# One page layout for all sixteen batches, and the shared experts ahead of the routed ones

**Profiler page.** The page is one execution under the profiler, slowest core; times in us unless marked ns, Lnnn a source line. Parts: engine busy times, 40 slices in busy tenths (PEclk is TensorE's granted clock), DMA queues, the critical chain, the costliest instruction groups (busy, mean ns, idle before and its releaser), DMA issues.

```text
span 602.0 us, 12676 instructions
## 1 busy us (share of the span) xinstructions
PE 447.6 (74%) x3204; PEld 364.4 (61%) x3204; DVE 473.2 (79%) x2424; ACT 376.9 (63%) x1090; POOL 390.5 (65%) x425
## 2 busy tenths in 40 slices
PE   2777888888878788752489999999999888888000
PEld 1545556555655455431378898889888888888000
DVE  6456888999898888976866668999999888888522
ACT  3466556555555555442279998888888988888000
POOL 3000577777777777777773047777777777777773
PEclk9987555565575655655579999999999999999655
DMA  6822344444434333333646567776777777774421
GB/s 176 268 67 89 114 142 136 138 137 136 137 137 137 114 100 127 134 130 133 211 124 169 146 169 184 191 183 185 186 194 187 202 204 201 191 200 122 119 62 39
DMA packets 98633, 90.64 MB, mean 151 GB/s; under 512 B 10560, under 2 KB 85312, under 8 KB 98560
## 3 DMA queue, kind: packets, MB, share of 16 engines
q1 hardware_dynamic: 85152, 64.26, 36.1%
q0 software_dynamic: 12288, 25.29, 15.0%
q10 hardware_dynamic: 1120, 0.28, 0.2%
HBM read 41.32 MB, written 48.46 MB: 149 GB/s over the span
## 4 chain that ended last, share of the span: by engine, by line
POOL 43%; issue 22%; PE 13%; ACT 9%; DVE 9%; ACTq 1%; DMA 1%; DVEq 1%; POOLq 0%
POOL pages L430 25%; POOL empty L463 8%; POOL p_t L463 7%; PE bank_s L1144 5%; PE bank_q L1144 3%; ACT d_now L482 3%; POOL rstd L420 2%; DVE xb L1074 2%; ACT gu_now L482 2%; ACT s_act L643 1%; PE bank_r L1144 1%; PE bank_o L1144 1%; DVE d_now L1062 1%; DVE h_t L1090 1%; ACT pxt L482 1%
## 5 line engine op out<-in xcount | busy, mean ns | idle before, releaser
L1144 PE MATMUL bank_s<-pxt,gu_now 128*128 128x64 f32 x1024 | 126.8, 278 | 16.6 <-ACT pxt L482 12.5
L1144 PEld LDWEIGHTS bank_s<-pxt,gu_now 128*128 128x128 f32 x1024 | 120.9, 194 | 24.1 <-ACT pxt L482 21.3
L463 POOL DMA_INDIRECT p_t<-results,place_i x96 | 91.4, 952 | 59.4 <-DMA results<-y_s 30.7
L430 POOL DMA_INDIRECT pages<-payload,place_i x96 | 93.3, 972 | 39.1 <-issue 27.9
L430 POOL DMA_INDIRECT pages<-payload_b,place_i x96 | 93.1, 970 | 28.5 <-issue 28.2
L463 POOL DMA_INDIRECT empty<-results,place_i x96 | 91.5, 953 | 29.3 <-issue 28.3
L1090 DVE TENSOR_TENSOR h_t<-bank_s,s_act 64x256 f32<-64x256 f32 x128 | 54.6, 426 | 28.4 <-ACT s_act L643 25.6
L482 ACT ACTIVATE gu_now<-w_gu 128x128 f32 x256 | 58.5, 298 | 14.5 <-DVE expert_i L1041 12.3
L482 ACT ACTIVATE d_now<-w_d 64x128 f32 x256 | 57.6, 294 | 1.6
L504 ACT ACTIVATE p_t<-bank_s 128x512 f32<-128x512 f32 x64 | 33.0, 603 | 40.6 <-PE bank_s L1144 40.6
L420 POOL TENSOR_TENSOR rstd<-ve,minus_half 128x4 f32<-128x4 f32 (+1 forms) x21 | 18.5, 882 | 46.1 <-DVE ve L906 43.1
(11 more groups left out here) (163 smaller groups left out, 984.8 us busy)
## 6 DMA issues: line engine op xcount, KB each, us to landing
pg<-pages SPq DMA_DIRECT2D x64, 258.0 KB
results<-y_s SPq DMA_DIRECT2D x64, 256.0 KB, 2.7
pages<-empty SPq DMA_DIRECT2D x21, 774.0 KB
w_gu<-in_expert_gu SPq DMA_DIRECT2D x16, 256.0 KB
w_d<-in_expert_d SPq DMA_DIRECT2D x32, 128.0 KB
out_x<-xb SPq DMA_DIRECT2D x16, 128.0 KB
xb<-in_x SPq DMA_DIRECT2D x3, 512.0 KB, 7.9
pages<-payload,place_i POOLq DMA_INDIRECT x96
```

The lines of the kernel that those rows point to most:

```text
L430: pool.indirect_dma_start(out=pages[:, :], out_offset=bass.IndirectOffsetOnAxis(ap=place_i[:, TPB * n + t, k:k + 1], axis=0), in_=payload[ ...
L463: pool.indirect_dma_start(out=ys[n % YS_SLOTS][:, k, :], out_offset=None, in_=results[0:landed * QUAD * P, :], in_offset=bass.IndirectOffs ...
L1144: return pe.matmul(dst, w, v, start=True, stop=True)
```

**Old kernel.**

- measured: 602.74 us, median of 3 (601.21 to 603.07)
- profiled execution: 603.76 us, span 602.0 us
- busy share of the span: DVE 79%, PE 74%, POOL 65%, ACT 63%
- chain that ended last: POOL 43%, issue 22%, PE 13%, ACT 9%, DVE 9%
- granted TensorE clock: 0.63 in 0 to 320 us, 1.00 in 320 to 560 us
- pages and quads: 256 pages, 64 quads
- pitch of the quads' products: starts at 335.09, 338.63, 342.06, 345.60 us: about 3.5 us
- last products of TensorE: before 560 us

**Reference program.**

```python
x = x + xattn(layernorm(x), ctx_768)           # x (16, 256, 128), ctx (16, 64, 96), 16 heads of 8
h = layernorm(x)
shared = silu(h @ sg_w.T) * (h @ su_w.T) @ sd_w.T
scores = sigmoid(h @ gate_w.T) + gate_bias      # 64 experts in 8 groups
# the 4 best groups stay; topk_w, topk_i = the 6 best experts in them; weights normed to sum 1
comb = zeros(T, 64).at[arange(T)[:, None], topk_i].add(topk_w)
g = silu(einsum('th,eih->eti', h, eg_w)) * einsum('th,eih->eti', h, eu_w)   # inner width 64
routed = einsum('eti,ehi,te->th', g, ed_w, comb)
out = x + shared + routed
```

**Change tried.** The pages are laid out once for all sixteen batches: 224 pages, 56 quads, and the first page load waits for the scatters of every batch. Since no quad's page is then loaded while there are scatters, the second payload buffer lies in the page buffers. The shared experts of batches 0 to 13 run before the first quad, with the results in banks of their own; TensorE holds those of 8 to 13 back until the scatters of the last odd batch's first tile have landed. Batches 14 and 15 keep their place around the first quad.

```diff
--- before.py
+++ after.py
@@ -50,21 +50,19 @@
 U = P // 2
 MOST_OPENED = TOK // U
 HALVES = P // U
-PAGES = (2 * E + B * TOK * TOPK // U) // HALVES
-SPLIT = B - 2
-SPLIT_UNITS = E + SPLIT * TOK * TOPK // U
+PAGES = (E + B * TOK * TOPK // U) // HALVES
 NQ = PAGES // QUAD
-SPLIT_QUAD = SPLIT_UNITS // HALVES // QUAD
 EXPERT = D
 PC = D + 1
 FILL = B * TOK * TOPK // P // B
 FIRST_FILL = PAGES % FILL
 FILLS = PAGES // FILL
+FILLS_AHEAD = 1 + (E // HALVES - FIRST_FILL) // FILL + 1
 FIRST_SUM = (E // HALVES + FILL) // QUAD + 4
 STORE_BEHIND = SLOTS + 2
 FIRST_STORE = FIRST_SUM + 2 * TPB + STORE_BEHIND
-SHARED_FIRST = 2
-SHARED_AT = FIRST_SUM - 3
+SHARED_EARLY = 8
+SHARED_LATE = B - 2
 SCALE = 1.0 / float(np.sqrt(DH))
 EPS = 1e-5
 BIG = 3.0e38
@@ -196,7 +194,7 @@
         pg_all = sb("pg", [P, SLOTS * QUAD, PC])
         pg = [pg_all[:, j * QUAD:(j + 1) * QUAD, :] for j in range(SLOTS)]
         payload = [buf.rearrange("p (t k) c -> p t k c", t=TPB)
-                   for buf in (sb("payload", [P, TPB * TOPK, PC])[:, :, :], sb("payload_b", [P, TPB * TOPK, PC])[:, :, :])]
+                   for buf in (sb("payload", [P, TPB * TOPK, PC])[:, :, :], pg_all[:, 0:TPB * TOPK, :])]
         digit = sb("digit", [P, QUAD])
         digits = sb("digits", [P, QUAD])
         expert_i = [sb(f"expert_i{j}", [P, 1], I32) for j in range(SLOTS)]
@@ -244,8 +242,7 @@
         y_done, y_ready, h_zeroed = sem("y_done"), sem("y_ready"), sem("h_zeroed")
         gu_lower, gu_upper, d_lower, d_upper = sem("gu_lower"), sem("gu_upper"), sem("d_lower"), sem("d_upper")
         sh_in, sh_silu, sh_ready, sh_done, sh_added = sem("sh_in"), sem("sh_silu"), sem("sh_ready"), sem("sh_done"), sem("sh_added")
-        sh_bank = (bank_r, bank_w)
-        fresh = sem("fresh")
+        sh_bank, sh_out = (bank_r, bank_w), (bank_q, bank_o)
         ys_in = [sem(f"ys_in{j}") for j in range(YS_SLOTS)]
         added, summed, out_done = sem("added"), sem("summed"), sem("out_done")
 
@@ -261,23 +258,9 @@
         def col(ap):
             return ap.rearrange("(p a) -> p a", a=1)
 
-        def pages_before(b):
-
-            return (E if b < SPLIT else 2 * E) // HALVES + FILL * (b + 1)
-
         def quads_before(b):
 
-            return pages_before(b) // QUAD
-
-        def fills_before(b):
-
-            return 1 + (pages_before(b) - FIRST_FILL + FILL - 1) // FILL
-
-        def shared_of(q):
-
-            b, odd = divmod(q - SHARED_AT, 2)
-            b += SHARED_FIRST
-            return (b, odd) if SHARED_FIRST <= b < B else (None, None)
+            return min((E // HALVES + FILL * (b + 1)) // QUAD, NQ)
 
         def on(n):
             return 0 <= n < B
@@ -344,10 +327,9 @@
                 load_experts(w)
                 if UPFRONT + w < FILLS:
                     prefill(UPFRONT + w)
-            def pages_complete(batches):
-                for i in range(2):
-                    for t in range(TPB):
-                        sp.wait_ge(scattered[i][t], 16 * TOPK * ((batches - i + 1) // 2))
+            for i in range(2):
+                for t in range(TPB):
+                    sp.wait_ge(scattered[i][t], 16 * TOPK * B // 2)
 
             def store_results(q):
                 j = q % SLOTS
@@ -361,10 +343,6 @@
             stored = 0
             for q in range(NQ):
                 j = q % SLOTS
-                if q == 0:
-                    pages_complete(SPLIT)
-                if q == SPLIT_QUAD:
-                    pages_complete(B)
                 if q >= SLOTS:
                     sp.wait_ge(packed, q - SLOTS + 1)
                     sp.wait_ge(pxt_done, q - SLOTS + 1)
@@ -422,7 +400,7 @@
             def wait_payload(n, t):
                 pool.wait_ge(place_ready, TPB * n + t + 1)
                 pool.wait_ge(payload_x, TPB * n + t + 1)
-                pool.wait_ge(prefilled, 16 * fills_before(n))
+                pool.wait_ge(prefilled, 16 * (n + FILLS_AHEAD))
 
             def scatter(n, t, first, after):
                 wait_payload(n, t)
@@ -643,9 +621,6 @@
                 act.activation(s_act[:, :, :, :].rearrange("p g h t -> p (g h t)"), gu_ps[q % 2][0:INTER, :], ACT.Silu).then_inc(act_ready, 1)
                 if q + 1 < NQ:
                     page_x(q + 1)
-                b, odd = shared_of(q)
-                if b is not None and not odd:
-                    shared(b)
                 if q == 0:
                     fetch_d_upper(0)
                     fetch_gu_upper(2)
@@ -664,11 +639,13 @@
                     act.wait_ge(sh_ready, b - 1)
                 act.activation(sh_act[b % 2][:, :], sh_bank[b % 2][:, 0:TOK], ACT.Silu).then_inc(sh_silu, 1)
 
+            for b in range(SHARED_LATE):
+                shared(b)
             act.wait_ge(experts_in, 48 * B)
             page_x(0)
             fetch_gu_upper(0)
             fetch_gu_upper(1)
-            for b in range(SHARED_FIRST):
+            for b in range(SHARED_LATE, B):
                 shared(b)
             for q in range(NQ):
                 quad(q)
@@ -806,11 +783,6 @@
                 dve.wait_ge(ranks_ready, n + 1)
                 if n > 0:
                     dve.wait_ge(placed, PLACE_STEPS * n)
-                if n == SPLIT:
-                    dve.memset(fill[:, :], 0.0).then_inc(fresh, 1)
-                    dve.memset(next_page[1 - n % 2][:, E - 1:E], float(SPLIT_UNITS + E)).then_inc(fresh, 1)
-                    dve.tensor_scalar(base2[:, :], iota_e[:, :], float(SPLIT_UNITS + 1), float(U), ALU.add, ALU.mult).then_inc(fresh, 1)
-                    dve.wait_ge(fresh, 3)
                 chained("filled_to", dve.tensor_tensor(filled_to[:, :], ranks[:, TPB, :], fill[:, :], ALU.add))
                 chained("rank", dve.tensor_tensor(rank[:, :, :], ranks[:, 0:TPB, :], both(fill), ALU.add))
                 for t in range(TPB):
@@ -1095,16 +1067,13 @@
                     pack_experts(2)
                     fetch_gu_lower(2)
                     fetch_d_lower(1)
-                    for b in range(SHARED_FIRST):
+                    for b in range(SHARED_LATE, B):
                         shared_sum(b)
                 elif q + 2 < NQ:
                     if q == 1:
                         fetch_d_lower(2)
                     fetch_gu_lower(q + 2)
                     fetch_d_lower(q + 2)
-                b, odd = shared_of(q)
-                if b is not None:
-                    shared_sum(b) if odd else shared_product(b)
                 combine_next(q)
 
             def shared_product(b):
@@ -1116,16 +1085,22 @@
 
             def shared_sum(b):
                 dve.wait_ge(sh_done, b + 1)
+                out_bank = (sh_out if b < SHARED_LATE else sh_bank)[b % 2]
                 xt = xb[:, bass.ds(TPB * b, TPB), :]
-                dve.tensor_tensor(xt, sh_bank[b % 2][:, 0:TOK].rearrange("p (t h) -> p t h", h=D), xt, ALU.add).then_inc(sh_added, 1)
-
+                dve.tensor_tensor(xt, out_bank[:, 0:TOK].rearrange("p (t h) -> p t h", h=D), xt, ALU.add).then_inc(sh_added, 1)
+
+            for b in range(SHARED_LATE):
+                shared_product(b)
+                if b > 0:
+                    shared_sum(b - 1)
+            shared_sum(SHARED_LATE - 1)
             dve.wait_ge(route, ROUTE_STEPS * B)
             dve.wait_ge(experts_in, 48 * B)
             pack_experts(0)
             fetch_gu_lower(0)
             pack_experts(1)
             fetch_gu_lower(1)
-            for b in range(SHARED_FIRST):
+            for b in range(SHARED_LATE, B):
                 shared_product(b)
             for q in range(NQ):
                 quad(q)
@@ -1331,14 +1306,17 @@
             def shared_gate_up(b):
                 cols = slice(b * TOK, (b + 1) * TOK)
                 if b >= 2:
-                    pe.wait_ge(sh_added, b - 1)
+                    pe.wait_ge(sh_ready, b - 1)
                 mm(sh_bank[b % 2][:, 0:TOK], sg_t[:, :], x_all[:, cols])
                 mm(sh_bank[b % 2][:, TOK:2 * TOK], su_t[:, :], x_all[:, cols]).then_inc(sh_in, 1)
 
             def shared_down(b):
                 pe.wait_ge(sh_ready, b + 1)
+                if 2 <= b < SHARED_LATE:
+                    pe.wait_ge(sh_added, b - 1)
+                out_bank = (sh_out if b < SHARED_LATE else sh_bank)[b % 2]
                 for t in range(TPB):
-                    end = mm(sh_bank[b % 2][:, t * D:(t + 1) * D], sh_h[b % 2][:, t * P:(t + 1) * P], sd_t[:, :])
+                    end = mm(out_bank[:, t * D:(t + 1) * D], sh_h[b % 2][:, t * P:(t + 1) * P], sd_t[:, :])
                 end.then_inc(sh_done, 1)
 
             pe.wait_ge(p_ready, RG * B)
@@ -1346,23 +1324,27 @@
             pe.wait_ge(ranks_ready, B)
             pe.wait_ge(shared_in, 32)
             pe.wait_ge(vblk_ready, 2 * B)
+            shared_gate_up(0)
+            for b in range(1, SHARED_LATE):
+                if b == SHARED_EARLY:
+
+                    pe.wait_ge(scattered[1][0], 16 * TOPK * B // 2)
+                shared_gate_up(b)
+                shared_down(b - 1)
```

(11 more changed lines are left out.)

**After the run.** New time over old: 1.040, so slower.

The changed kernel takes 628.19 us (median of 10 runs, 624.63 to 630.43) and the kernel before 602.98 us (median of 10, 601.21 to 606.97). The ratio is 1.040, with a 95% interval of 1.037 to 1.043: slower by about 25 us. The profiled execution has a span of 628.7 us, against 602.0 us before.

A forecast was written before the change was run, and what follows sets the result against it. GpSimd was taken to pace the kernel from the first scatter on, so the first gather's start counts: 331.5 + 46 = 377.5 us, about 25 later, making 602.7 + 25 = 628 us, range 620 to 635.

The forecast's parts named there:

- the end: On GpSimd to the kernel's end: 192 gathers at 1.257 us each after the first, then 9 us of landing, adding and storing.
- the first gather: On GpSimd: first gather issued at 377.5 us, about 25 later than before.
- The load: First page load: waits for batch 15's scatters, last issued at 321.36, plus 0.96 and 3.06 of landing, so 325.4 us.
- The first products: First gate and up products on TensorE: page in at 328.4 us, products at 331.5.
- this delay: Ahead of the first products: perhaps two us later if six shared batches, let loose only late, overrun.
- From first products to first gather: Stretch before the gathers: 49.1 us may shrink by about 3, to 46, by shared work in the gap and TensorE's clock.
- off the path: Outside the chain to the first gather: saved quads, three fills of pages and shared experts' slots between quads.
- The eight quads that are saved: Quads during the gathers: eight of about 3.5 us each saved off the path, since quads already outran the gathers.
- The shared experts' slots between quads: Between quads: slots of the shared experts saved, but off the path that sets the time.
- The prediction's rival: GpSimd's gathers: pitch 1.13 us under lighter traffic gives back 25 us, ending at 602; faster 3%, within 0.3% 3%.
- The clock: TensorE at the first quad: starts at a higher clock than the 3.65 us products before show.

**Why the prediction was right.**

**What sets the end.** The prediction read the end as the first gather, plus 192 gathers at GpSimd's pitch, plus 9 us. It holds in the changed kernel: first gather at 378.70 us, last at 619.62, span 628.7, and no gather between them waited more than 0.3 us. **The main cause of the slowdown is that the first page load now waits for the scatters of the last two batches**, 24 scatters of 1.26 us. It was issued at 324.01 us instead of 294.00, and the first gather started 25.95 us later, of the 26.7 us that the span grew. With nothing but that wait changed in the kernel before, it took 627.8 us; the changed kernel takes 628.2 and the kernel before 603.0. With the wait moved by one batch instead of two it took 616.3 us.

**The terms of the sum.** The load was put at 325.4 us and went out at 324.01, 1.4 us earlier. The larger part of this is a slip of the prediction. It added the 0.96 us of the last scatter's instruction and 3.06 us of landing, but those 3.06 us, in the chain of waits of the kernel before, run from 290.86, and that is the start of the scatter's instruction:

```profile
290.86 0.95 POOL L430 DMA_INDIRECT pages<-payload_b,place_i  x1 [0.30 <-issue]
```

So the instruction was counted twice (1.0 us). The landing was also 0.7 us shorter: 2.37 us from the last scatter's start to the load (321.64 to 324.01). The Trainium skill's page "Perfetto Trace Analysis", in its section on a DMA instruction of GpSimd, says that the profiled end is when the descriptors are written, not when the data has arrived. This trace agrees: a scatter takes 0.96 us on GpSimd, and the load that waits for the last one goes out 1.4 us after its end (322.59 to 324.01).

The first products were put at 331.5 and came at 331.33. That agreement has two misses in it that cancel: the load went out 1.4 us earlier, and shared work stood in front of the first transposes for 1.5 us. They began 4.47 us after the load, and 2.97 us after it with TensorE's wait for the last scatters taken out, so that all the shared work ahead was done before the load. The prediction had named this delay, as two us perhaps, and left it out of its sum.

From load to first products it took 7.3 us instead of 9.7. In the kernel before, 4.3 us of the 9.7 passed between the first transposes (297.00) and VectorE's first look at the page (301.27), as VectorE was routing the next batch. In the changed kernel that routing is over and it is 0.5 us (328.48 to 329.02). The prediction had allowed for this, by counting only the 2.4 us behind that look.

**From first products to first gather.** Before it was 49.1 us; the prediction expected 3 us less, for a better clock at the start. The clock was better: the granted share was 1.00 from 325 us on, where it had been 0.50 in 295 to 305 us and 0.58 in 305 to 310. But it took 47.4 us, only 1.7 us less. The second quad's products came 2.6 us sooner after the first's than before, and 0.8 us of that was lost again at the third's, which waited 1.45 us for ScalarE's copy of the transposed pages. What a faster TensorE would wait for was not in the sum. This is why the first gather came at 378.70 and not at the 377.5 forecast.

**How far the number is luck.** The forecast was 628 us and the median 628.19. The first gather came 1.2 us later than forecast, the gathers took 0.75 us more than before, and the profiled span grew by 26.7 us, where the medians grew by 25.2; the ten executions of the changed kernel lie between 624.6 and 630.4 us. So the mechanism is borne out, and an agreement within 0.2 us is chance.

**What was called off the path.** The eight quads that are saved, at 3.5 us each, would be 28 us if quads set the end. The kernel before with only its start made late still has them, and took 627.8 us against 628.2 without them. That excludes anything like 28 us, but not a few us, as the interval of the first is 4 us to either side. TensorE was done at 588 us with 64 quads and at 543 with 56, in both cases before the last batch's gathers, which begin near 606 to 609 us. So these 28 us are idle time of engines that already waited. The shared experts' slots between quads aren't worth anything measurable either: with the shared experts put back between quads, the changed kernel took 627.2 us.

**The way in which it might not have been slower.** The prediction's rival was a shorter pitch of the gathers under lighter traffic. The pitch went from 1.257 to 1.261 us. The traffic hardly moves it: in the changed kernel it is 1.267 us in 420 to 500 us, where the core moves 198 GB/s, and 1.249 in 560 to 600 us, at 62 GB/s. That is 0.02 us, where the rival needed 0.13. With 64 quads and a late start the pitch was 1.257 again. (By the prediction's own terms its rival ends at 603 us, not at 602.)

**The clock.** The prediction counted on TensorE starting at its higher level, of 2.4 GHz, because of the shared work in the gap. It did start there (first products 1.97 us, against 3.65 before), but the first products came out about as short without that work. With only the start made late, after 32.3 us of idleness, the transposes and the shared products of two batches ran at the lower level, 1.2 GHz (granted clock 0.50), and the first gate and up products took 1.90 us. The Trainium skill's page "TensorE: Matmul & The Clock Gate", in its part on the clock gate, gives 1.2 GHz for an array that has been idle and 2.4 GHz for a busy one. The transposes' 1.09 us after the idle time, against 0.61 later, agrees.

What the shared work ahead is worth is small, and no median shows it. From the first page load to the first gather it took 54.7 us in the changed kernel, 56.3 with the shared experts put back between the quads, and 59.3 in the kernel before with only its start made late, where TensorE's clock fell for two quads.

**What to carry to other kernels.**

When one engine's queue of fixed-pitch operations runs to the end of a kernel, the end moves with the moment that queue can start, and hardly with the work of the other engines. Before giving up an early start to save work, read which engine is idle at that moment and what it waits for: here an overlap with two batches' scatters was worth 25 us, and the eight extra quads that it cost were free, to within the 4 us that the measurement can tell. And ask what an engine will wait for once it is faster: of 2.6 us that TensorE won at the start, 0.8 were lost to ScalarE one quad later. An edit of one wait in the old kernel is the cheapest check of such a reading.

**What the runs showed of the hardware.**

The granted clock also fell while TensorE was at work. With only the start made late, the products of the quads at 342.56 and 348.59 us took 3.68 and 3.52 us, where those at 330.36 and 354.29 took 1.90, and no idle time of TensorE above 1.45 us lay between. The granted clock was 0.98 in 330 to 335 us and 0.55 in 345 to 355. With the split one batch later the same came in the products at 328.37 and 334.39 us (3.67 and 3.51). In the changed kernel the granted clock was 1.00 in all of 325 to 365 us. It also had an idle time of 1.45 us there. It fits that the first products were followed by the first gather after 52.3 us in the two kernels with that drop and after 47.4 in the changed one: the two slow quads took 4.7 us more than two at the pitch of 3.5. Shorter falls came in the two other variants that leave TensorE idle ahead of the first page. With the shared experts put back between the quads, the products at 343.69 us took 2.49 us, after 32.7 us of idleness; with the shared work ahead but not held back, those at 342.50 took 2.39, after 5.8 us. What sets the fall off was not tried.
